# State-space layer with a sparse feed-forward on 8 cores: the causal mask moved from TensorE to a clamp on VectorE, two products moved to GpSimd, and four reorderings around them

### What is the reference?

```python
xn = _layernorm(x)
# state-space branch: 64 heads of 64, state 128, chunks
z, xBC, dt = split(xn @ in_proj_w.T)
x, B, C = split(silu(causal_conv(xBC) + conv_b))
L = exp(segsum(A * dt))              # lower triangle only, zero above it
Y_diag = einsum('bcln,bcsn,bhcls,bcshp->bclhp', C, B, L, X)
new_states = ...                     # states decayed from chunk to chunk
Y_off = einsum('bcln,bchpn,bhcl->bclhp', C, prev_states, exp(A_cum))
y = Y_diag + Y_off + x * D
y = norm_w * rms_normed(y) * silu(z)
attn = y @ out_proj_w.T
# experts: 8, the best 2 of each token, silu between up and down
out = einsum('te,teo->to', scores, (silu(xn @ Wup.T + bup)) @ Wdown.T + bdown)
result = x_in + attn + out
```

### What was edited?

It does seven things. (1) In phase 1 VectorE and ScalarE work one tile further ahead, so that a tile's cast to bf16 stands before the previous tile's small eviction. (2) The up weights of an expert are gathered in quarters, and the product waits for each quarter. (3) The two mask matmuls of an item are gone; VectorE clamps the exponents in PSUM at 4.7 before the exponential, and the zeros above the diagonal come from the second mask alone. (4) The skip product and the decay of the state run on GpSimd. (5) The decay factors' loads are issued by ScalarE instead of SyncE. (6) Three quarters of the output weights are cast to bf16 in DRAM during items 40 to 111 and loaded from there, by ScalarE's queue. (7) The first tile of phase 4's gated rows and expert rows is loaded in item 117; for that, buffers of phases 3 and 4 are laid out anew.

```diff
@@ phase 1, vector @@
+            def cast_hi(t):
+                b = t % 2
+                e.wait_ge(s_ap, t + 1)
+                if t >= 2:
+                    e.wait_ge(s_thi, 2 * (t - 1))
+                    e.wait_ge(s_hst[b], 16 * (t // 2))
+                e.tensor_copy(hi[b][:, :], xnf[b][:, :]).then_inc(s_hi, 1)
+
+            def sub_lo(t):
+                b = t % 2
+                e.wait_ge(s_hi, t + 1)
+                if t >= 2:
+                    e.wait_ge(s_tlo, 2 * (t - 1))
+                e.tensor_tensor(lo[b][:, :], xnf[b][:, :], hi[b][:, :],
+                                ALU.subtract).then_inc(s_lo, 1)
+
+            def evict_hi(t):
+                for j in range(2):
+                    e.wait_ge(s_thi, 2 * t + j + 1)
+                    e.tensor_copy(self.xnT[:, 8 * j:8 * j + 8, t * 128:(t + 1) * 128],
+                                  pb[j][:, :].bitcast(BF16).rearrange("p (k c) -> p k c", k=8)
+                                  ).then_inc(s_evh, 1)
+
             e.memset(epsc[:, :], EPS_LN).then_inc(s_prep, 1)
             stats(0)
+            nb(0)
+            stats(1)
+            cast_hi(0)
+            nb(1)
             e.wait_ge(s_c, 32)
             e.tensor_copy(wsmv[:, :, 64:72], wg1v).then_inc(s_prep, 1)
             e.wait_ge(s_prep, 2)
             e.tensor_tensor(wsmv[:, :, 72:80], wg1v, wsmv[:, :, 64:72],
                             ALU.subtract).then_inc(s_prep, 1)
-            nb(0)
             for t in range(NTT):
-                b = t % 2
+                sub_lo(t)
+                if t + 2 < NTT:
+                    stats(t + 2)
+                evict_hi(t)
+                if t + 2 < NTT:
+                    nb(t + 2)
                 if t + 1 < NTT:
-                    stats(t + 1)
-                e.wait_ge(s_ap, t + 1)
-                if t >= 2:
-                    e.wait_ge(s_thi, 2 * (t - 1))
-                    e.wait_ge(s_hst[b], 16 * (t // 2))
-                e.tensor_copy(hi[b][:, :], xnf[b][:, :]).then_inc(s_hi, 1)
-                if t + 1 < NTT:
-                    nb(t + 1)
-                e.wait_ge(s_hi, t + 1)
-                if t >= 2:
-                    e.wait_ge(s_tlo, 2 * (t - 1))
-                e.tensor_tensor(lo[b][:, :], xnf[b][:, :], hi[b][:, :],
-                                ALU.subtract).then_inc(s_lo, 1)
-                for j in range(2):
-                    e.wait_ge(s_thi, 2 * t + j + 1)
-                    e.tensor_copy(self.xnT[:, 8 * j:8 * j + 8, t * 128:(t + 1) * 128],
-                                  pb[j][:, :].bitcast(BF16).rearrange("p (k c) -> p k c", k=8)
-                                  ).then_inc(s_evh, 1)
+                    cast_hi(t + 1)
                 if t >= 1:
                     small(t - 1)
...
@@ phase 1, scalar @@
             e.wait_ge(s_prep, 1)
-            lnexp(0)
-            apply(0)
+            for t in range(2):
+                lnexp(t)
+                apply(t)
             for t in range(NTT):
-                if t + 1 < NTT:
-                    lnexp(t + 1)
-                    apply(t + 1)
+                if t + 2 < NTT:
+                    lnexp(t + 2)
...
@@ phase 2, pool and tensor @@
-            def up_weights(h, c):
-                e.indirect_dma_start(wbuf[h][:, :], None, self.wup_h[h],
+            def up_weights(q, c):
+                e.indirect_dma_start(self.w_piece(q), None, self.wup_h[q],
                                      bass.IndirectOffsetOnAxis(self.wi[:, c:c + 1], 0),
                                      bounds_check=row, oob_is_err=False
-                                     ).then_inc(self.s_wl[h], 16)
+                                     ).then_inc(self.s_wl[q], 16)
 
             def rows(b):
...
                 for u in ups(n):
                     b, h = divmod(u, 2)
-                    if u >= 1:
-                        c, g = divmod(u - 1, 2)
-                        if c + 1 < NBLK:
-                            e.wait_ge(s_um, u)
-                            up_weights(g, c + 1)
                     if h == 0 and b + 2 < NBLK:
                         rows(b + 2)
+                    if b + 1 < NBLK:
+                        e.wait_ge(s_uk, u + 1)
+                        up_weights(2 * h, b + 1)
+                        e.wait_ge(s_um, u + 1)
+                        up_weights(2 * h + 1, b + 1)
             for q in range(4):
                 e.wait_ge(s_um, 2 * NBLK - 1 + q // 2)
...
-                for k in range(KT):
-                    m = e.matmul(bank[:, :], xT[b % 2][:, k * 128:(k + 1) * 128],
-                                 wbuf[h][:, k * 512:(k + 1) * 512],
-                                 start=False, stop=(k == KT - 1))
-                m.then_inc(s_um, 1)
+                for kh in range(2):
+                    e.wait_ge(self.s_wl[2 * h + kh], 16 * (b + 1))
+                    for k in range(8 * kh, 8 * kh + 8):
+                        m = e.matmul(bank[:, :], xT[b % 2][:, k * 128:(k + 1) * 128],
+                                     wbuf[h][:, k * 512:(k + 1) * 512],
+                                     start=False, stop=(k == KT - 1))
+                    m.then_inc(s_um if kh == 1 else s_uk, 1)
...
@@ phase 3, sync @@
         def sync(e):
-            def load_decay(k):
-                e.wait_ge(s_dm, k - 2)
-                self.load_dl(e, k)
-                self.load_dr(e, k)
-
             def store_y(k):
                 fs, c = divmod(k, NCH)
                 e.wait_ge(s_ye, 4 * (k + 1))
@@ -1398,10 +1428,10 @@
                 e.dma_start(self.ys_h[b * 128:(b + 1) * 128, u * 512:(u + 1) * 512],
                             yst[n % 4][:, :]).then_inc(s_ys[n % 4], 16)
 
+            for b in range(2):
+                e.wait_ge(self.s_xst[b], 16 * 32)
             for k in range(NI):
                 fs, c = divmod(k, NCH)
-                if k + 3 < NI:
-                    load_decay(k + 3)
...
+                if k == LATE:
+                    e.wait_ge(s_zm, 5 * NCH)
+                    for b in range(3):
+                        e.wait_ge(s_ygst[b], 16 * len(range(b, 7 * NCH + 1, 3)))
+                    e.dma_start(self.ygc0, self.ygt_h[0]).then_inc(self.s_ygc[0], 16)
...
@@ phase 3, pool (LATE = 7 * NCH + 5) @@
+            def skip_x(k):
+                fs = k // NCH
+                e.wait_ge(s_x[(k // 4) % 2], 16 * (k // 8 + 1))
+                e.wait_ge(s_df, fs + 1)
+                if k >= 2:
+                    e.wait_ge(s_yd, k - 1)
+                e.tensor_tensor(XD[k % 2][:, :].rearrange("p (j c) -> p j c", j=4), x_item(k),
+                                dfx[fs % 2][:, :].rearrange("p (j c) -> p j c", j=4), ALU.mult
+                                ).then_inc(s_xD, 1)
+
+            def decay_state(k):
+                e.wait_ge(s_p16, n_state(k))
+                e.tensor_tensor(bth(P32[:, :]), bth(P32[:, :]), hq(gg, k), ALU.mult
+                                ).then_inc(s_pg, 1)
...
+            skip_x(0)
             for k in range(NI):
+                if 1 <= k % NCH < NCH - 1:
+                    decay_state(k)
+                if k + 1 < NI:
+                    skip_x(k + 1)
...
+                if 40 <= k < 112 and k % 3 == 0:
+                    n = (k - 40) // 3
+                    o, q = divmod(n, 8)
+                    cols = slice(q * 2048, (q + 1) * 2048)
+                    e.dma_start(self.wob_h[o, :, cols], self.wo_h[1 + o, :, cols]
+                                ).then_inc(self.s_wob[o], 16)
+                if k == LATE:
+                    e.wait_ge(s_zm, 5 * NCH)
+                    for b in range(4):
+                        e.wait_ge(s_ys[b], 16 * (NDU // 4))
+                    self.gather_rows(e, slot, 0, self.ya0, self.yb0)
...
@@ phase 3, tensor @@
                 for b2 in range(2):
-                    e.matmul(pb[1 + b2][:, :], dl[k % 4][:, :],
-                             dr[k % 3][:, b2 * 512:(b2 + 1) * 512], start=True, stop=False)
-                for b2 in range(2):
-                    m = e.matmul(pb[1 + b2][:, :].rearrange("p (h l) -> p h l", h=4),
-                                 self.id16[:, :],
-                                 neg[:, :].unsqueeze(1).broadcast_to([128, 4, CH]),
-                                 start=False, stop=True)
+                    m = e.matmul(pb[1 + b2][:, :], dl[k % 4][:, :],
+                                 dr[k % 3][:, b2 * 512:(b2 + 1) * 512], start=True, stop=True)
                 m.then_inc(s_dm, 1)
...
@@ phase 3, scalar: in dexp the wait for s_dm becomes one for s_cl @@
+                if k + 3 < NI:
+                    self.load_dl(e, k + 3)
+                    self.load_dr(e, k + 3)
...
@@ phase 3, vector: skip_x and decay_state are gone @@
+            def clamp(k):
+                e.wait_ge(s_dm, k + 1)
+                e.tensor_scalar(pall[:, 512:1536], pall[:, 512:1536], 4.7, None, ALU.min
+                                ).then_inc(s_cl, 1)
...
```

(119 more changed lines are left out.)

59 lines of the change are left out of this document (16 added, 43 removed).

### What does the profiler show before the change?

The page is one execution under the profiler, slowest core; times in us unless marked ns, Lnnn a source line. Parts: engine busy times, 40 slices in busy tenths (PEclk is TensorE's granted clock), DMA queues, the critical chain, the costliest instruction groups (busy, mean ns, idle before and its releaser), DMA issues. The chain is left out here.

```text
span 2862.0 us, 43401 instructions; the slowest of 8 cores (2800.7 to 2862.0 us)
## 1 busy us (share of the span) xinstructions
PE 2478.8 (87%) x13892; PEld 1173.6 (41%) x13892; DVE 1273.2 (44%) x1962; ACT 1065.3 (37%) x1826; POOL 341.5 (12%) x367
## 2 busy tenths in 40 slices
PE   4677889798999988986889999898998843999999
PEld 2444444344444444442334444343443421444443
DVE  3443553343333233236675565455665721333331
ACT  3444333333433333334665555454554510000000
POOL 0000011111121111111221111111110010000000
PEclk9778999999999999996899999899999976999998
DMA  9331252666364365246675365554725177444431
GB/s 203 108 114 71 52 122 67 137 121 136 86 139 105 94 127 116 83 106 149 162 178 129 79 152 105 112 106 110 147 82 104 36 199 148 168 156 136 159 121 41
DMA packets 172913, 340.88 MB, mean 119 GB/s; under 512 B 56760, under 2 KB 122552, under 8 KB 156696
## 3 DMA queue, kind: packets, MB, share of 16 engines
q0 software_dynamic: 53344, 156.34, 29.8%
q1 hardware_dynamic: 112824, 180.19, 19.0%
q10 hardware_dynamic: 6528, 1.57, 0.3%
HBM read 880.53 MB, written 96.50 MB: 341 GB/s over the span
## 5 line engine op out<-in xcount | busy, mean ns | idle before, releaser
L871 PE MATMUL psumAll<-xnTb,wx 128*128 128x512 bf16 x2176 | 490.1, 381 | 2.1 <-PEq L452 2.1
L1939 PE MATMUL psumAll<-wo,ygc 128*128 128x512 bf16 x1536 | 344.7, 387 | 46.0 <-DVE acc L1900 46.0
L1487 PE MATMUL psumAll<-wzs,xnTb 128*128 128x512 bf16 x1536 | 349.0, 380 | 12.5 <-DVE early L1690 12.5
L871 PEld LDWEIGHTS psumAll<-xnTb,wx 128*128 128x128 bf16 x2176 | 211.7, 98 | 250.0 <-issue 8.3
L1534 PE MATMUL psumAll<-wbuf,early 128*128 128x512 bf16 x1248 | 306.1, 390 | 9.1 <-DMA wbuf<-wdn,wi 9.1
L853 PE MATMUL psumAll<-wbuf,upbuf 128*128 128x512 bf16 x1248 | 303.0, 399 | 0.0
L1016 DVE SCALAR_TENSOR_TENSOR cacc<-psumAll,convw_s,cacc 128x1023 f32<-128x1023 f32 (+2 forms) x204 | 260.7, 1278 | 11.1 <-DVE cacc L1016 0.5
L1939 PEld LDWEIGHTS psumAll<-wo,ygc 128*128 128x128 bf16 x1536 | 151.4, 99 | 238.0 <-issue 83.6
L1443 POOL DMA_INDIRECT wbuf<-wdn,wi x152 | 155.4, 1022 | 707.1 <-PE psumAll L1534 687.7
L1487 PEld LDWEIGHTS psumAll<-wzs,xnTb 128*128 128x128 bf16 x1536 | 144.3, 98 | 173.6 <-issue 16.0
L1690 DVE SCALAR_TENSOR_TENSOR early<-early,psumAll 128x512 bf16<-128x512 f32 x96 | 66.0, 688 | 282.1 <-ACT early L1580 262.2
(11 more groups left out here) (224 smaller groups left out, 2841.8 us busy)
## 6 DMA issues: line engine op xcount, KB each, us to landing
ys<-yst SPq DMA_DIRECT2D x156, 128.0 KB
wx<-wx POOLq DMA_DIRECT2D x34, 512.0 KB
xt<-x SPq DMA_DIRECT2D x16, 1024.0 KB, 7.5
xg<-xgst SPq DMA_DIRECT2D x64, 256.0 KB
early<-xg SPq DMA_DIRECT2D x32, 512.0 KB
ygt<-ygs SPq DMA_DIRECT2D x128, 128.0 KB
ygc<-ygt SPq DMA_DIRECT2D x16, 1024.0 KB, 8.4
acc<-x SPq DMA_DIRECT2D x16, 1024.0 KB, 6.7
```

Of the source, the lines that this page charges most:

```text
L871: m = e.matmul(pb[conv_bank(n, b2)][:, :], wx[j % 3][:, k * 128:(k + 1) * 128], self.xnT[:, k, t0:t0 + 512], start=(k == 0), stop=(k == KT ...
L1487: m = e.matmul(pb[0][:, :], self.xnT[:, j, c * CH:(c + 1) * CH], wz[fs % 2][:, j * 512:(j + 1) * 512], start=(j == 0), stop=(j == KT - 1))
L1939: m = e.matmul(pb[n % 4][:, :], ygc[t % 3][:, j * 128:(j + 1) * 128], wo_block(s, j), start=(j == 0), stop=(j == 31))
```

### How long did it take before?

| what | value |
| --- | --- |
| median of 3 runs | 2842.08 us (2838.41 to 2863.81) |
| profiled execution, its time and its span | 2863.81 us, 2862.0 us |
| TensorE matmul busy | 2478.8 us (87%) |
| VectorE, ScalarE, GpSimd busy | 1273.2, 1065.3, 341.5 us |
| VectorE, one decay of the state (f32, 128x512) | 0.684 us |
| VectorE, one skip product (bf16, 128x512) | 0.419 us |
| TensorE waits for the second set of decay factors | 19.0 us in 4 times |
| TensorE's wait for the mask constant | 11.6 us |
| TensorE's waits for the gated rows in phase 4 | 27.9 us in 2 times |
| DMA busy share, 2300 to 2350 and 2350 to 2400 us | 0.88 and 1.04 |

### Faster or slower?

Faster: a run takes 6.7% less time than it did.

The changed kernel took 2647.56 and 2668.06 us, 0.9332 of the kernel before (95% interval 0.9195 to 0.9468). Run again four times it took 2648.85 us in the median (2642.43 to 2661.95), 0.9298 of before (0.9252 to 0.9344). The profiled execution took 2668.06 us. It became about 7 per cent faster, some 200 us.

The account below looks back on a forecast made before the run. TensorE was taken to set the time, its waits and the lower clock beside them being the reserve. Gains 55 + 40 + 30 + 12 + 65 + 45 = 247 us, less 40 of costs: 2842 - 247 + 40 = 2635 us, range 2560 to 2720.

Parts of the forecast that it names:

- the first stage: First stage: normalising ahead meets the 83.2 us wait for the cast tile; the first load's 18.9 stays; 55 us off.
- The up weights: Up products: gathering the up weights in quarters should take 40 of the 54.0 us wait.
- The mask off TensorE: Items: a mask pair starts 0.44 us before what follows, so 128 items hold 56 us; 45 counted.
- that step: Items: VectorE gives 0.42 and 0.68 us to GpSimd, takes a clamp of about 1.2; its 4.8 us in 8.3 stay.
- The forecast's way to a slower kernel: Items: GpSimd over 2 us a product, VectorE standing still; an item grows 8.3 to 10.6 us, total 2934 us.
- 40 us against its gains: Costs set against the gains: GpSimd's two operations beside VectorE, longer chain to the exponential, extra cast traffic through DRAM; 40 us.
- The last stage: Last stage: 46.0 and 27.9 us hang on gathered rows and first ygc tile; early loads and bf16 weights give 65.
- The decay factors' loads and the mask constant: Moving decay-factor loads off the store queue takes 30 of 39.3 and 19.0 us; the mask constant's 11.6 us wait goes.

### Why was the prediction right in its sum and wrong in its terms?

The forecast of 2635 us was 14 below the 2648.85 us that the changed kernel took when run again, and far inside its range of 2560 to 2720, and "faster" was right. Most of the waits that it named did go, but few of its sizes were right. Too little for the two early stages and too much for the rest cancelled, and that the sum came so near is luck.

**The main cause of the gain is the first stage.** VectorE used to wait for TensorE's small product of an earlier tile and evict it, then work out the statistics of the tile behind the one to be cast, and only then cast the tile that TensorE needed, so TensorE stood still once in every tile. On core 1 before:

```profile
205.83 0.24 DVE L321 COPY smallS<-psumAll 128x80 f32<-128x80 f32 x1 [8.34 <-PE psumAll L432]
205.99 2.46 DVE L307 BATCH_NORM_STATS2 bnst<-xt 128x6 f32<-128x512 f32 x4
...
208.79 1.23 DVE L339 CAST xhi<-xnf 128x2048 bf16<-128x2048 f32 x1
...
210.28 1.87 PE L408 MATMUL psumAll<-id,xhi 128*128 128x128 bf16 x16 [4.55 <-DVE xhi L339]
...
211.94 5.55 PE L419 MATMUL psumAll<-early,xnTb 128*128 128x512 bf16 x16
...
218.22 3.62 PE L419 MATMUL psumAll<-early,xnTb 128*128 128x512 bf16 x16
```

With the statistics moved ahead of the large evictions, the cast ahead of the small one, and ScalarE a tile further ahead, the stage went from 295.8 to 199.2 us (201.1 when run again). With only VectorE's and ScalarE's order there put back, the stage took 295.9 us and the span was 98 us longer, nearly half of the whole gain; SyncE's new order, kept in that run, gave none of it.

**Where that term was mis-sized: 55 us forecast, 95 measured.** The forecast named the lower clock beside the waits but gave it no us: it counted the waits alone, 83.2 us less the first load of 18.9 and a margin. The waits fell by about 61 us. The rest, 34 us, is TensorE's own busy time, 196 to 162 us (medians of the cores) for the same 1536 matmuls, as the granted clock rose from 0.83 to 0.98. Every tile's wait had cost clock as well as time. In the lines above, 16 matmuls took 5.55 us after the wait and the next 16 took 3.62. The windows of these two stretches have a granted clock of 0.50 (1.2 GHz) and 1.00 (2.4 GHz), the third number from the end:

```profile
211.00:215.00 4.00, 4.00 (x19) 2.08 (x18) 3.53 (x4) 2.10 (x1) 0.00 (x0) 0.50 0.83 244
217.00:221.00 4.00, 4.00 (x32) 2.27 (x30) 0.00 (x0) 2.90 (x3) 0.00 (x0) 1.00 0.03 8
```

The Trainium skill, TensorE: Matmul & The Clock Gate, section "HAM oscillation — how this bites in real kernels", tells of a kernel whose waits between groups of matmuls sent the clock back to the lower level each time; here the trace agrees, 0.83 with a wait in each of 16 tiles and 0.98 with the first alone.

**The up weights: 40 us forecast, 60 measured.** The forecast took the slowest core's wait, 54.0 us, and left a quarter of it. The cores waited 65 us in the mean, and 56 of that went. TensorE's busy time fell by a further 13 us, from 887.8 to 874.4, as the clock went from 0.95 to 0.98, and other waits of the stage grew by 7 us. With the halves put back alone, the second stage took 981.7 us instead of 921.8.

**The mask off TensorE: 45 us forecast, 20 measured.** The forecast put the clamp against the two products that VectorE gives away and held that VectorE stays at 4.8 us busy in an item of 8.3; that step failed twice. The figure is a mean of the middle items used for all, and even there VectorE came to 6.4 us in 8.1. In the middle 80 items TensorE remained the limit, and the price of 0.44 us a pair was exact: without the clamp and with the mask products they took 685.1 us instead of 649.8. But the first 31 items have no z projection on TensorE, and VectorE, with the clamp of 1.23 us in each, is busy 181 of 200 us. There the clamp made them 13.7 us longer, and the last 17 items 1.2. Whether VectorE's load did that, or the longer chain from the exponents through the clamp to the exponential, no run separates, but the chain is the likelier: with the decay and the skip product back on VectorE it was busy 9 us less there and the stretch only 2 us shorter, while without the clamp TensorE's wait for the exponential (9 us in the mean of the cores) was gone and that for ScalarE's evictions fell from 16 to 4.

**GpSimd's products: a risk that was seen, of the wrong kind.** The forecast's way to a slower kernel had each product above 2 us; they took 1.04 us (decay) and 1.33 (skip product). Both slow VectorE's operations that have two inputs in SBUF: the masking took 0.68 us alone and 1.58 in the mean where a GpSimd product overlapped it (109 of 128, one core), the gating 0.46 and 0.92 (116 of 128). The eviction of the diagonal product, with one input in PSUM, took 0.68 us alone and 0.68 in the 95 times that it ran beside them too. With both products back on VectorE its busy time in the items fell from 792 to 756 us, and the span was the same to 1 us. So the offload is neutral. The forecast had set 40 us against its gains, for GpSimd beside VectorE, the longer chain to the exponential and the cast's traffic; the first of the three took nothing from the time. The Trainium skill, SBUF — State Buffer, section "Who interferes with whom", states that a VectorE instruction with two SBUF inputs contends with a GpSimd instruction that reads SBUF, and that one with at most one SBUF input (outside its two-port modes) does not; the trace agrees with both halves, with these numbers.

**The cast of the output weights: part of the 40 us, and 18 in fact.** With the output weights loaded as f32 in the last stage instead, the middle items took 632.2 us instead of 649.8. It earned 32 us in the last stage (546.4 without, 514.2 with), so by these two stages it is worth 14, and by the span 23 (2649.2 us without it, 2626.0 with it).

**The last stage: 65 us forecast, 38 measured.** The wait of 46.0 us for the first accumulator went, but a new one of 25.9 us came, in the mean of the cores 30: TensorE's bias product needs the scores, and their small load is issued behind a tile of gated rows while 12 MB of weights, that tile and the residual rows start at once. In the trace of core 2 the residual rows issued at 2116 us were awaited until 2165. The early loads are worth about 6 us, little more than the 4 us by which this stage differs between traces: without the cast but with them the stage took 546.4 us, and before 552.5. Whether the scores waited behind their own queue or behind all traffic was not tried.

**The decay factors' loads and the mask constant: 42 us forecast, little seen.** TensorE's waits for the factors fell in the mean of the cores from 46 to about 10 us in the items, but in the first 31 items others took their place: 15 us for evictions, 9 for the exponential behind the clamp, 8 for the masking. No run put these loads back alone; what the items gained, 12 us, less the mask's 20 and with the cast's 18 added, leaves about 10 us for them and all else, by subtraction. The wait of 11.6 us for the mask constant became one of 10 us for TensorE's own queue at the same place, and the passage to the items went from 30.9 to 29.4 us.

Added up (before to the changed kernel run again): first stage 95, second 61, passage 2, items 12, last stage 38; 208 us by stage, 209 by span. The forecast had 55, 40, 12, 35 (45 + 30 less 40) and 65, which is 207. The two early stages gave 61 us more than forecast, the items, the passage and the last stage 60 less.

### What carries over to other kernels?

A wait that returns in every tile costs more than its own length when the granted clock beside it is low: price it as the wait plus the busy time times what the clock would give back. An operation taken off the limiting engine is worth its full length only where that engine is the limit, so price each stretch by its own engines: the same clamp cost 0.44 us an item in the first stretch and saved as much in the next. Before elementwise work goes to GpSimd, look at what VectorE will be running beside it; with two SBUF inputs there, the work saved on VectorE can come back as longer operations.

### What was not expected of the hardware?

- The slowing by GpSimd is larger than the work it takes over. The skip product and the decay take 0.42 and 0.68 us on VectorE; on GpSimd they add 0.75 us to the masking (1.44 against 0.68, means over the items) and 0.45 to the gating (0.88 against 0.43).
- The masking beside a skip product took 1.64 us when it began 0.25 us after it, though only 1.08 us of that product were left: the 0.96 us that it lost are nearly all of that overlap.
- Whoever comes second is not the only one to lose: the skip product took 1.15 us with nothing of VectorE beside it (3 of 128), and 1.33 in the mean and up to 1.70 beside operations with both inputs in SBUF.
